# Two groups of four heads weighted together in the second layer of a two-layer transformer kernel

## What was changed

In steps 36 to 63 the PE, DVE and ACT run a new `merged_step` in place of `short_step`. Groups 2 and 3 of job i-2 are weighted together in slot 0, groups 0 and 1 of job i-1 in slot 4, each pair in one run of matmuls into the two halves of `o_bank`, and ACT copies both halves in one instruction. The probabilities of all four groups are kept, two of them in `probs_more`, which takes the place of the feed-forward's `hid_h` and `hid_l`. The V projection is cut into two halves, in slots 5 and 6 instead of slot 5, the turn of the attention rows goes from slot 4 to slot 5, and ACT's and DVE's work moves with them: `take_v` from slot 6 to slot 7, `attn_high` behind the exponential of slot 5 instead of before it, `attn_low` from slot 5 to 6, `gainB` from slot 6 to 7. Step 36 still weights job 34's group 3 alone, and step 63 weights job 62's group 2 alone in slot 6. The sums, matmuls and their sizes stay as they were.

```diff
--- before.py
+++ after.py
@@ -125,6 +125,8 @@
             pass
         wl = [sb(f"wl{c}", [P, WCOLS], F32R) for c in range(4)]
         stack = sb("stack", [P, STACKS, SLOTS, 2, S], F32R)
+        with nc.sbuf_tensor("probs_more", [P, 2, TT, 4, S], F32) as probs_more:
+            pass
         with nc.sbuf_tensor("stage02", [P, WCOLS], F32) as stage02:
             pass
         hid_h = sb("hid_h", [P, FT, S], F32R)
@@ -251,6 +253,11 @@
         def gate_of(p):
             return gated[:, p % GATES]
 
+        def probs_of(j, g):
+            if j < SHORT:
+                return probs[:, g % 2]
+            return (probs, probs_more)[g // 2][:, g % 2]
+
         PARTS = (slice(0, 512), slice(512, 768), slice(768, 1024))
 
         def columns(w, first, last):
@@ -375,8 +382,21 @@
                 for k in range(TT):
                     for h in range(4):
                         last = mm(o_bank[32 * h:32 * h + HD + 1, 0:S], val[:, j % VALS, k, 4 * g + h, :],
-                                  probs[:, g % 2, k, h, :], start=k == 0, stop=k == TT - 1, skip_group_check=True)
+                                  probs_of(j, g)[:, k, h, :], start=k == 0, stop=k == TT - 1, skip_group_check=True)
                 last.then_inc(n.pv_made, 1)
+
+            def pv_pair(j, first):
+                wait(pe, n.exped, j, SLOTS, 2 * first + 4)
+                wait(pe, n.o_taken, j, 4, first)
+                if first == 0:
+                    wait(pe, n.v_taken, j, 1, 1)
+                for g in (first, first + 1):
+                    c = (g - first) * S
+                    for k in range(TT):
+                        for h in range(4):
+                            last = mm(o_bank[32 * h:32 * h + HD + 1, c:c + S], val[:, j % VALS, k, 4 * g + h, :],
+                                      probs_of(j, g)[:, k, h, :], start=k == 0, stop=k == TT - 1, skip_group_check=True)
+                    last.then_inc(n.pv_made, 1)
 
             def last_step():
                 j = JOBS - 1
@@ -473,6 +493,17 @@
                     last = exact(o[:, tt * D:(tt + 1) * D], [((nah[:, k, c], nal[:, k, c]),
                                                              (w(wh[0], k, 512, 768), w(wl[0], k, 512, 768))) for k in range(KT)])
                 last.then_inc(n.v_made, 1)
+
+            def project_v_half(j, tt):
+                if tt == 0:
+                    wait(pe, n.lowA, j, 1, 1)
+                    take_bank(j, "V", n.v_taken, j + 1)
+                o = bank(j, "V")
+                c = slice(tt * P, (tt + 1) * P)
+                last = exact(o[:, tt * D:(tt + 1) * D], [((nah[:, k, c], nal[:, k, c]),
+                                                         (w(wh[0], k, 512, 768), w(wl[0], k, 512, 768))) for k in range(KT)])
+                if tt == TT - 1:
+                    last.then_inc(n.v_made, 1)
 
             def project_out(j):
                 wait(pe, n.a_low, j, 1, 1)
@@ -631,6 +662,38 @@
                         turnA(4)
                     if sl == 7:
                         turnB(0)
+
+            def merged_step(i):
+                for sl in range(SLOTS):
+                    attend(i, sl)
+                    if sl == 0:
+                        if i == SHORT + 1:
+                            pv(i - 2, 3)
+                        else:
+                            pv_pair(i - 2, 2)
+                        max_turn(i - 1, 1)
+                    if sl == 1 and on(i + 1):
+                        project_qk(i + 1, 0)
+                    if sl == 2:
+                        o_turn(i - 2)
+                    if sl == 3 and on(i + 1):
+                        project_qk(i + 1, 1)
+                    if sl == 4:
+                        pv_pair(i - 1, 0)
+                        max_turn(i, 0)
+                    if sl == 5:
+                        turn_attn(i - 2)
+                        if on(i + 1):
+                            project_v_half(i + 1, 0)
+                    if sl == 6:
+                        if i == JOBS - 1:
+                            pv(i - 1, 2)
+                        if on(i + 1):
+                            project_v_half(i + 1, 1)
+                        if on(i + 2):
+                            turnA(i + 2)
+                    if sl == 7:
+                        project_out(i - 2)
 
             def short_step(i):
                 for sl in range(SLOTS):
@@ -720,8 +783,9 @@
             third_step()
             for i in range(SHARED, SHORT):
                 long_step(i)
-            for i in range(SHORT, JOBS):
-                short_step(i)
+            short_step(SHORT)
+            for i in range(SHORT + 1, JOBS):
+                merged_step(i)
             last_step()
             last_rows()
 
@@ -1155,6 +1219,28 @@
                         if on(i + 1, 1):
                             qk1_lower(i + 1, 1)
 
+            def merged_step(i):
+                for sl in range(SLOTS):
+                    maxima(i, sl)
+                    if sl == 0:
+                        if on(i + 1):
+                            norm_lowA(i + 1)
+                        add_res(i - 3)
+                    if sl == 1:
+                        sumsB(i - 3)
+                    if sl == 2 and on(i + 1):
+                        qk1_lower(i + 1, 0)
+                    if sl == 3:
+                        norm_o(i - 2)
+                    if sl == 4 and on(i + 1):
+                        qk1_lower(i + 1, 1)
+                    if sl == 5:
+                        moments(i - 3, 1, n.msB, False)
+                    if sl == 6:
+                        attn_low(i - 2)
+                    if sl == 7:
+                        gainB(i - 3)
+
             def short_step(i):
                 for sl in range(SLOTS):
                     if on(i):
@@ -1325,10 +1412,14 @@
 
                 g, h = sl // 2, 2 * (sl % 2)
                 wait(act, n.t_made, j, SLOTS, sl + 1)
-                if h == 0:
+                if h == 0 and j <= SHORT and g < 2 or h == 0 and j < SHORT:
                     wait(act, n.pv_made, j, 4, g - 1)
+                elif h == 0 and j == SHORT:
+                    wait(act, n.down_made, B - 1, 2, 2)
+                elif h == 0:
+                    wait(act, n.pv_made, j - 1, 4, g + 1)
                 pair = s_pair if j == JOBS - 1 and sl % 2 == 1 else t_pair
-                A(probs[:, g % 2, :, h:h + 2, :].rearrange("p k j q -> p j k q"),
+                A(probs_of(j, g)[:, :, h:h + 2, :].rearrange("p k j q -> p j k q"),
                   pair[:, :, :].rearrange("p c (k q) -> p c k q", k=TT), ACT.Exp,
                   scale=HD ** -0.5 if on(j, 0) else 1.0).then_inc(n.exped, 1)
 
@@ -1337,6 +1428,12 @@
                 if g == 0:
                     wait(act, n.o_turned, j - 1, 2, 2)
                 A(oT[:, g, :], o_bank[:, 0:S], ACT.Copy).then_inc(n.o_taken, 1)
+
+            def take_o_pair(j, first):
+                wait(act, n.pv_made, j, 4, first + 2)
+                if first == 0:
+                    wait(act, n.o_turned, j - 1, 2, 2)
+                A(oT[:, first:first + 2, :], o_bank[:, :].rearrange("p (g s) -> p g s", g=2), ACT.Copy).then_inc(n.o_taken, 2)
 
             def affineA(j):
                 o = bank(j, "TA")
@@ -1549,6 +1646,36 @@
                         if on(i + 2):
                             affineA(i + 2)
 
+            def merged_step(i):
+                for sl in range(SLOTS):
+                    if sl == 2 and on(i + 1):
+                        qk1_higher(i + 1, 0)
+                    if sl == 4 and on(i + 1):
+                        qk1_higher(i + 1, 1)
+                    if sl == 7:
+                        if on(i + 1):
+                            take_v(i + 1)
+                        if on(i + 2):
+                            affineA(i + 2)
+                    exps(i - 1, sl)
+                    if sl == 0:
+                        if i == SHORT + 1:
+                            take_o(i - 2, 3)
+                        else:
+                            take_o_pair(i - 2, 2)
+                        take_m(i - 1, 1)
+                    if sl == 1 and on(i - 4, 1):
+                        scale_row(i - 4)
+                    if sl == 4:
+                        take_o_pair(i - 1, 0)
+                        take_m(i, 0)
+                    if sl == 5:
+                        attn_high(i - 2)
+                    if sl == 6 and i == JOBS - 1:
+                        take_o(i - 1, 2)
+                    if sl == 7 and on(i + 2):
+                        norm_highA(i + 2)
+
             def short_step(i):
                 for sl in range(SLOTS):
                     if sl == 2 and on(i + 1):
```

## What the kernel has to compute

```python
h = _sln(hidden, w, ln_g, ln_b, Wg, bg, Wb, bb)
qkv = (h @ Wqkv.T + bqkv).reshape(B, N, num_heads, hd, 3)
q, k, v = ...                                   # (B, 16, 256, 16) each
energy = jnp.einsum('bhqd,bhkd->bhqk', q, k)
att = jax.nn.softmax(energy, axis=-1) / D ** 0.5
out = jnp.einsum('bhqk,bhkd->bhqd', att, v)     # the weighted sums
out = jnp.moveaxis(out, 1, 2).reshape(B, N, D)
h1 = out @ Wp.T + bp + hidden
h2 = _sln(h1, w, ln_g, ln_b, Wg, bg, Wb, bb)
return h2 + h1
```

## The kernel as it stood

| | before |
|---|---|
| median of 3 runs | 1810.34 us (1810.18 to 1810.74) |
| the profiled execution | 1810.98 us |
| span in its profile | 1809.2 us |
| PE busy | 1768.7 us (98%) |
| DVE busy | 1392.8 us (77%) |
| ACT busy | 1325.7 us (73%) |
| PE's share of the chain that ended last | 93% |
| weighted sums (L377) in that chain | 13% |

### Profiler output for the unedited kernel

How to read it: one execution, slowest core, us unless ns; L and a number is a source line. 1 busy time by engine, 2 the same in 40 slices (tenths; PEclk the granted TensorE clock), 3 DMA queues, 4 the chain that set the end, 5 groups by cost and what they waited for, 6 DMA issues and landing times.

```text
span 1809.2 us, 45206 instructions
## 1 busy us (share of the span) xinstructions
PE 1768.7 (98%) x17232; PEld 1456.3 (80%) x17232; DVE 1392.8 (77%) x2534; ACT 1325.7 (73%) x2126; POOL 442.3 (24%) x386
## 2 busy tenths in 40 slices
PE   7799999999999999999999999999999999999997
PEld 6578888888888888888888888888777777777774
DVE  6877777777777777777777777666888888888887
ACT  3576777677777777777777777766878787888875
POOL 1313232323232323322332322101111111111112
PEclk9899999999999999999999999999999999999999
DMA  6422222222232222222322223122445554545452
GB/s 182 147 91 86 92 82 92 91 94 86 88 99 85 91 89 96 80 94 87 97 79 93 90 94 106 66 90 97 136 144 146 143 148 144 151 138 157 136 154 83
DMA packets 133591, 196.59 MB, mean 109 GB/s; under 512 B 21569, under 2 KB 57953, under 8 KB 132994
## 3 DMA queue, kind: packets, MB, share of 16 engines
q1 hardware_dynamic: 131858, 191.73, 35.0%
q10 hardware_dynamic: 1520, 1.97, 0.4%
HBM read 49.86 MB, written 25.23 MB: 42 GB/s over the span
## 4 chain that ended last, share of the span: by engine, by line
PE 93%; DVE 3%; issue 1%; DMA 1%; ACT 1%; SPq 0%; ACTq 0%; POOL 0%; DVEq 0%; POOLq 0%
PE d_banks L291 20%; PE d_banks L292 16%; PE d_banks L293 16%; PE o_bank L377 13%; PE s_pair L345 12%; PE d_banks L297 9%; PE t_pair L366 6%; DVE mx L792 1%; DMA x_in<-in_x 0%; DMA qk_sw<-qk 0%; DVE atl L958 0%; ACTq L1312 0%; DVE qk_hl L993 0%; SPq L1793 0%; ACT probs L1331 0%
## 5 line engine op out<-in xcount | busy, mean ns | idle before, releaser
L792 DVE TENSOR_REDUCE mx<-s_pair 128x4 f32<-128x1024 f32 x508 | 621.2, 1223 | 206.0 <-PE s_pair L345 201.9
L1331 ACT ACTIVATE probs<-t_pair 128x1024 f32<-128x1024 f32 x508 | 522.0, 1028 | 260.7 <-PE t_pair L366 254.5
L291 PE MATMUL d_banks<-nbh,wh 128*128 128x256 f32 x1024 | 298.9, 292 | 0.8 <-DVE qk_hl L993 0.7
L292 PE MATMUL d_banks<-nbh,wl 128*128 128x256 f32 x1024 | 287.9, 281 | 0.0
L293 PE MATMUL d_banks<-nbl,wh 128*128 128x256 f32 x1024 | 286.9, 280 | 0.0
L377 PE MATMUL o_bank<-probs,val 128*17 128x256 f32 x4096 | 273.4, 385 | 0.1
L345 PE MATMUL s_pair<-stack 48*128 48x256 f32 x2032 | 257.4, 332 | 13.0 <-DVE mx L792 11.4
L345 PEld LDWEIGHTS s_pair<-stack 48*128 48x128 f32 x2032 | 152.4, 186 | 91.2 <-issue 32.5
L291 PEld LDWEIGHTS d_banks<-nbh,wh 128*128 128x128 f32 x1024 | 192.6, 188 | 32.9 <-issue 28.7
L366 PE MATMUL t_pair<-stack 49*128 49x256 f32 x2032 | 204.2, 279 | 0.8 <-ACT probs L1331 0.6
L292 PEld LDWEIGHTS d_banks<-nbh,wl 128*128 128x128 f32 x1024 | 192.7, 188 | 0.0
(11 more groups left out here) (157 smaller groups left out, 3757.0 us busy)
## 6 DMA issues: line engine op xcount, KB each, us to landing
stack<-qk_hl SPq DMA_DIRECT2D x753, 128.0 KB, 2.8
qk_sw<-qk SPq DMA_DIRECT2D x256, 64.0 KB, 2.0
x_in<-in_x SPq DMA_DIRECT2D x32, 256.0 KB, 3.2
x_res<-in_x SPq DMA_DIRECT2D x32, 256.0 KB, 2.6
mid<-x_rowed SPq DMA_DIRECT2D x32, 256.0 KB, 2.4
mid_n<-x_nrm SPq DMA_DIRECT2D x32, 256.0 KB, 3.2
x_in<-mid_n SPq DMA_DIRECT2D x32, 256.0 KB, 5.7
x_res<-mid SPq DMA_DIRECT2D x32, 256.0 KB, 5.1
```

The lines of the kernel that those rows point to most:

```text
L291: mm(o, ah, bh, start=start and k == 0, stop=False, skip_group_check=True)
L292: mm(o, al, bh, start=False, stop=False, skip_group_check=True)
L792: V.tensor_reduce(mx[:, half, :, s::HALF].rearrange("p q c -> p c q"), pair[:, :, :].rearrange("p c (q k) -> p c q k", q=TT), AX_X, ALU.ma ...
L1331: A(probs[:, g % 2, :, h:h + 2, :].rearrange("p k j q -> p j k q"), pair[:, :, :].rearrange("p c (k q) -> p c k q", k=TT), ACT.Exp, scale= ...
```

## Timing with the edit

Change in run time: +0.24%.

The changed kernel takes 1814.89 us (median of 10 runs, 1813.68 to 1816.91), the kernel before beside it 1810.54 us (10 runs, 1808.38 to 1812.01): a ratio of 1.0024, with a 95% interval of 1.0017 to 1.0032. It is slower by about 4.4 us, where 6 us less had been forecast.

What follows compares the result with a forecast made beforehand. The PE's order of blocks bounds the short steps. Merges save 0.54 us a step, 0.31 comes back, leaving 0.23, over 27 full steps 6.2 us: 1804.5 us, range 1800.0 to 1809.0.

Steps and rivals of the forecast that it cites:

- what comes back by the emptied slots: Slots 2 and 6, which lose their sums: 0.20 us returned in slot 2 and 0.11 in slot 6, 0.31 a step.
- What bounds the kernel: Short steps: the PE issues block after block with hardly a wait, so its order of blocks bounds them.
- The size of the gain: Weighted sums: leaving the four column groups costs 0.27 us, paid once per pair, so two merges save 0.54 us a step.
- The bank of the maxima: ACT's wider copy, ahead of the small copy freeing the next projection's bank, may cost some hundredths of a us each step.
- The way to the other side: Wide copy behind the late sums holds up bank and exponentials by 0.4 us a step: 1815 us; slower given 0.07.
- Slot 2 held by the maxima: Slot 2 needs 1.80 us of PE work but waits for the maxima: lasts 1.89 us, returning 0.11 + 0.09 = 0.20.
- The further 0.11 us for turns straight behind the transposed scores: Slot 2: first full-array matmul takes 0.39 us behind the transposed scores, 0.28 behind the sums: 0.11 us more.
- the 0.11 us put down to slot 6: Slot 6, without its sums: the first full-array matmul behind the transposed scores takes 0.39 us against 0.28, returning 0.11.
- The halved V projection and the moved turns: They change no PE work, and the slots they go to stay above 1.89 us; no cost was given.

## Review

### Why the prediction was wrong

The kernel became slower by 0.24% (1810.54 to 1814.89 us), where it had been forecast to become faster, at 1804.5 us. The main cause of the measured outcome is one PSUM bank, d bank 2 (the third of `d_bank`), which holds the turned maxima, then the first and then the second q/k projection. The merged sums end later, and ACT, which had copied the maxima ahead of the sums, now copies them behind; so the first projection, in slot 1, waits for the bank. And the shortened slot 2 brings the second projection, in slot 3, to the same bank before DVE has read the first out of it. The two waits make slots 1 and 3 0.14 and 0.17 us longer in a step of 18.5 us. With the first projection written into `o_bank` instead, all else as changed, both slots had their old lengths and the kernel took 1806.67 us, 8.2 us less and 0.24% under the kernel before. With single groups in slots 0, 2, 4 and 6 and all else as changed, slots 1 and 3 had their old lengths too.

That 1806.67 us lies inside the range of the forecast, 1800 to 1809 us, but in part by luck: two errors of the sum work against each other. The merges save 0.24 us a step and not 0.54, and what comes back by the emptied slots is 0.13 and not 0.31.

- **What bounds the kernel.** That the order of the PE's blocks bounds the short steps held for the kernel before, in which the PE has the chain of a short step to itself. It was no longer the whole of it after the change: the chain of a merged step contains the maxima of slot 2, DVE's work on the low parts of the first projection (what their high parts, rounded to fp32r, leave over) behind them, and a stretch of "issue", for which the profile names no cause, before each projection.
- **The size of the gain, wrong by more than half.** The prediction took the starts of one group's sixteen matmuls as evenly spaced, 0.68 us over fifteen gaps, 0.045 us each, so sixteen at 0.72 us, and put 0.27 us down to leaving the four column groups. But the four column groups run at once, and their matmuls start in rounds of four: the blocks last 0.41 us for 4 matmuls, 0.84 for 12, 1.06 for 16 and 1.92 for 32, which is some 0.216 us for every further round. Sixteen starts hold only three gaps between rounds, and the fourth round's share is no cost of leaving. A group needs 4 x 0.216 = 0.87 us and leaving costs 0.12. Two merges so save 0.24 us a step, not 0.54. With the turn of the maxima put between the two groups, so that the PE leaves twice as often, slots 0 and 4 grew by just 0.12 us each. The two blocks below are cut off by the end of the stretch shown, and so hold fewer rounds, the first from the kernel with the turn between, the second from the changed one:

```profile
1421.86 0.41 PE L397 MATMUL o_bank<-probs_more,val 128*17 128x256 f32 x4
```

```profile
1421.46 0.84 PE L397 MATMUL o_bank<-probs_more,val 128*17 128x256 f32 x12
```

The Trainium skill, "TensorEngine Tiling (Array Packing)", section Key Properties, says that a change of tiling mode (not just of the tile) drains the TensorE, and that different tiles can run their matmuls in parallel. The traces agree in kind: rounds of four, and 0.12 us for leaving; a drain as such they don't show.

- **The bank of the maxima, named and sized too small.** The prediction said that ACT's wider copy stands before the small copy that frees the bank of the next projection, and gave it "some hundredths" of a us. It makes slot 1 0.14 us longer: the pair ends later within its slot than one group did, the small copy now stands behind the copy of the sums, and that copy, of 512 columns, takes 0.60 us instead of 0.36. With that small copy and its turn moved ahead of the pair, slot 1 lost 0.19 us and the kernel took 1810.17 us, level with the one before. ACT's old order alone, with the turn left behind the pair, wasn't tried. (The wait is longer than 0.14, since before the change slot 1 ended with some 0.05 us of waiting for the maxima.)
- **The way to the other side, near in time and half right.** The prediction's strongest case against itself was that the wide copy holds up the bank and the exponentials by 0.4 us a step, and it gave 1815 us, the time that was measured. The bank was held up, but slot 1 grew by 0.14 us. The exponentials held nothing up: the transposed scores, which wait for them, start 0.34 to 0.35 us behind the scores in each slot, before and after. The rest of the loss is the second wait, which that case doesn't have.
- **The second wait for the same bank, missed.** Slot 2 lost its weighted sums and went from 2.68 to 1.83 us. In it the bank's reader, DVE, first does the maxima and then the low parts of the first projection (1.23 and 0.87 us), and the second projection, which comes to the bank too early, makes slot 3 0.17 us longer. The prediction checked that the moved slots stay above what the maxima need, and not above what maxima and low parts need together before the bank is handed on. The Trainium skill's "PSUM — Partial Sum Buffer", section "PSUM bank collisions raise a hardware error", asks for semaphores by bank and quadrant rather than by address. The kernel does so, and the second projection waits until both halves of the bank are read out; no run here shows a collision, and a wait by halves wasn't tried.
- **Slot 2 held by the maxima, right in kind.** It was forecast at 1.89 us, returning 0.20 us in all, and measured at 1.83. In it 0.13 to 0.14 us goes to waiting: the eight turns and the way to the scores take 1.16 us where 1.02 was enough before. With the first projection in `o_bank`, a ninth turn in slot 2 changed neither the slot's length nor the time (1805.97 against 1806.67 us), the same turn in slot 3 cost 1.7 us. The further 0.11 us for turns straight behind the transposed scores isn't seen there. Nor does the 0.11 us put down to slot 6 show in the sum: slots 4 to 6 together went from 6.83 to 6.72 us, nearly all that their merge saves.
- **The halved V projection and the moved turns, taken to cost nothing, nearly right.** With single groups and all else as changed the kernel took 1812.38 us, 0.10% over the one before (0.01 to 0.20%), and its step 0.07 us more.

The sum with the measured terms: -0.24 for two merges, +0.13 of waiting in slot 2, +0.14 and +0.17 for the bank, and -0.02 that is left over: +0.18 us in the step shown. On average the steps from 39 to 61 grew by 0.16 us, from 18.32 to 18.48; with the first and last ones and a wait of 0.8 us for one load in step 38, all the merged steps up to 62 grew by 4.6 us in the timelines, where the medians differ by 4.4.

### What to carry to other kernels

Before pricing a stride in a packed mode, look at how the starts cluster: with four column groups count rounds, not instructions, and price a merge by the second group's full rounds. When work leaves a slot, walk through every buffer whose writer now comes earlier, and add up the whole queue of its reader, not only the instruction that paces the slot. And where a bank is the trouble, a second buffer, or the small copy put ahead of the large one, can undo the loss: 1814.9 us became 1806.7 with the second buffer, a gain over the kernel before, and 1810.2 with the small copy first, level with it. A large share of "issue" in the chain isn't yet a cost: the kernel with 14% of "issue" in its chain is among the fastest, at 1806.0 us.

### What the runs showed of the hardware

Matmuls of 256 columns in four column groups start four at a time within 0.02 us, and the next four 0.216 us later; leaving the mode costs 0.12 us beyond the last round. One 128-column turn ahead of a projection costs 0.07 us and not the 0.11 by which a ninth turn lengthens a block of eight (1.09 to 1.20 us), since the projection behind it starts 0.08 us after it; straight behind the transposed scores the projection's first matmul lasts 0.39 us, behind the turn 0.37.
